# Attention outputs kept in SBUF, a shorter slot table, and first expert rows requested one stage earlier

### What is the reference?

```python
mod = (silu(c) @ wmod).reshape(2, 6, 1, 256)
sa, ca, ga, sb, cb, gb = (mod[:, i] for i in range(6))
ga, gb = (sign(z) * maximum(abs(z), 0.25) for z in (ga, gb))   # sign(0) = 1
h = layernorm(x) * (1 + ca) + sa
x = x + ga * (attention(h, W_qkv) @ W_o.T)
h = layernorm(x) * (1 + cb) + sb
e = argmax(h @ Wg + bg)                                         # per token
x = x + gb * (gelu(h @ W1[e] + b1[e]) @ W2[e] + b2[e])
```

### What was edited?

The attention results go to two SBUF buffers that outlive the stage: batch 0 to a new one, `early`, batch 1 over the values of batch 0 in `vall[0]`. The mixing stage transposes its tiles from there and writes the normalised rows back in place. `g.mod` is loaded at the end of attention, as its room serves as staging buffer before. A chunk's tokens are placed in the same round of vector steps as they are chosen, and `SCATTER` goes from 16 to 13 tiles. The slot tables hold one slot per partition and not all slots on each. Half of the tails are issued from ScalarE's queue. SyncE requests the rows of slots 0 and 1 at the end of the mixing stage, and slot 1 is transposed in the middle of slot 0's up product.

```diff
@@ attention, SyncE
-                sp.dma_start(g.mod[:], g.mod_rows...).then_inc(g.mix_in, 16)
...
-                    elif kind == "norm":
-                        sp.wait_ge(s_read, s_at["norm", r, a] + 1)
-                        sp.dma_start(g.att_rows[r, :, a * TPC:(a + 1) * TPC, :], on[:, a % 2, :, :]
-                                     ).then_inc(o_out[a % 2], 16)
                 sp.wait_ge(split, 3 * PAIRS)
                 store_part(2 * CHUNKS - 1)
-                for i in range(2):
-                    sp.wait_ge(o_out[i], 16 * NIT * CPB // 2)
+                sp.dma_start(g.mod[:], g.mod_rows...).then_inc(g.mix_in, 16)
@@ attention, VectorE
-                    if q >= 2:
-                        v.wait_ge(o_out[c % 2], q // 2 * 16)
-                    nc.vector.tensor_tensor(on[:, c % 2, :, :].rearrange("p t (j d) -> p t j d", j=G),
+                    rows, cols = (g.early, g.vall[0])[r // NG], r % NG * G * HD
+                    nc.vector.tensor_tensor(rows[:, c * TPC:(c + 1) * TPC, cols:cols + G * HD]
+                                            .rearrange("p t (j d) -> p t j d", j=G),
                                             sums[:, :, :, 0:HD],
...
+def load_slot(sp, g, i):
+    u = i % 2
+    r = sp.value_load(g.start[i:i + 1, 0:1], min_val=0, max_val=FILL)
+    sp.dma_start(g.ht[:, u, 0:TILES[i], :],
+                 g.sorted_h[bass.ds(r, TILES[i] * P), :].rearrange("(n p) d -> p n d", p=P)
+                 ).then_inc(g.h_in[u], 16)
+    e = sp.value_load(g.expert[i:i + 1, 0:1], min_val=0, max_val=E - 1)
+    sp.dma_start(g.b1c[:, u, :], g.b1_cols[bass.ds(e, 1)].rearrange("a p n -> p (a n)")).then_inc(g.h_in[u], 16)
@@ mixing
-        MIX, NORM, SCALED, TURN, GATE, SCATTER = 1, 2, 3, 6, 7, 4 * TPC
+        MIX, NORM, SCALED, TURN, GATE, SCATTER = 1, 2, 3, 6, 7, 3 * TPC + 1
-        COUNT = TPC + GATE + 6
+        COUNT = TPC + GATE + 4
...
-                load_at(0)
-                load_x(0)
-                for n in range(1, NAT):
-                    load_at(n)
-                    if n < NX - 1:
-                        load_x(n)
+                for n in range(NX - 1):
+                    load_x(n)
...
                 sp.wait_ge(tails_set, 1)
-                for e in range(E):
-                    r = sp.value_load(tails[0:1, e:e + 1], ...)
-                    sp.dma_start(g.sorted_h[bass.ds(r, TS), :]..., g.filler...).then_inc(tails_out, 16)
+                for e in range(E // 2):
+                    fill_tail(sp, e)
                 for i in range(NX):
                     sp.wait_ge(x1_out[i], 16 * len(range(i, NCH, NX)))
+                sp.wait_ge(tables_set, 2)
                 sp.wait_ge(tails_out, 16 * E)
+                sp.wait_ge(scattered, 16 * NT)
+                for i in range(2):
+                    load_slot(sp, g, i)
@@ mixing, TensorE
-                    if t == 0:
-                        pe.wait_ge(at_in[n % NAT], 16 * NG * (n // NAT + 1))
...
+                    if u >= COUNT and (u - COUNT) % TPC == 0:
+                        count((u - COUNT) // TPC)
                     if 0 <= u - GATE < NT:
                         gate(u - GATE)
                     if 0 <= u - TURN < NT:
                         turn(u - TURN)
-                    if u >= COUNT and (u - COUNT) % TPC == 0:
-                        count((u - COUNT) // TPC)
@@ mixing, ScalarE, behind the last tile
+                act.wait_ge(tails_set, 1)
+                for e in range(E // 2, E):
+                    fill_tail(act, e)
@@ mixing, VectorE
-                    if 7 <= k < 12 and 1 <= n <= NCH:
-                        put(n - 1, k - 7)
+                    if k >= 12 and 0 <= n < NCH:
+                        put(n, k - 12)
...
-                for u in range(NT + TPC + GATE + 4):
+                for u in range(NT + TPC + GATE + 1):
@@ experts, TensorE
+                        if i == 0 and f == FC // 2:
+                            turn_in(1)
...
                     up(i)
-                    if i + 1 < SLOTS:
+                    if 0 < i < SLOTS - 1:
                         turn_in(i + 1)
```

More of the change, by code:

```diff
@@ L803, in _ @@
                 nc.gpsimd.memset(ones[:], 1.0).then_inc(ones_set, 1)
-                nc.gpsimd.memset(vall[:, :, H * VC:VROW], 0.0).then_inc(vp_set, 1)
                 for b in range(B):
-                    nc.gpsimd.memset(vall[:, b * NT // B:(b + 1) * NT // B, 0:H * VC]
+                    nc.gpsimd.memset(vall[b][:, :, H * VC:VROW], 0.0).then_inc(vp_set, 1)
+                for b in range(B):
+                    nc.gpsimd.memset(vall[b][:, :, 0:H * VC]
                                      .rearrange("p n (h c) -> p n h c", c=VC)[:, :, :, HD], 1.0).then_inc(vp_set, 1)
@@ L921, in stage_attention @@
         o_copied, r_done = sem("o_copied"), sem("r_done")
-        o_out = [sem(f"o_out{i}") for i in range(2)]
         MOPS = 3
-        wst = sb("wst", [P, 2, PART])
+        wst = g.mod[:].rearrange("p b i d -> p (b i d)").rearrange("p (u n) -> p u n", u=2)
         wp2 = g.parts[:].rearrange("p b s n -> p (b s n)").rearrange("p (b s n) -> p b s n", b=2, s=2)
@@ L1315, in stage_mix, with fill_tail @@
         x1_v = g.x1_rows.rearrange("(n t p) d -> n p t d", p=P, t=TPC)
-        NS2 = SLOTS + 2
-        spare = [at[:, i].rearrange("p t d -> p (t d)") for i in range(NAT)]
         amount, units, more = sb("amount", [P, E]), sb("units", [P, E]), sb("more", [P, 1])
-        over = spare[1][:, 0:E * NT].rearrange("p (e n) -> p e n", e=E)
+        over = sb("over", [P, E, NT])
         both, first, shift = sb("both4", [P, 2, E]), sb("first", [P, 2, E]), sb("shift4", [P, 2, E])
         cum = sb("cum", [P, 2, 2, E])
[L1323 to L1326, removed]
+        past, come, inside, row = (sb(n, [P, 2, E]) for n in ("past", "come", "inside", "row4"))
+        pos, some, row_f, exp_f = (sb(n, [P, 2]) for n in ("pos", "some", "row_f", "exp_f"))
+        begin, whose = sb("begin", [P, 1]), sb("whose", [P, 1])
         tails = sb("tails", [P, E], i32)
+        tables_set = sem("tables_set4")
         dve, tails_set, tails_out = sem("dve4"), sem("tails_set"), sem("tails_out")
         region = g.const[:, C_REGION:C_REGION + E]
-        MIX, NORM, SCALED, TURN, GATE, SCATTER = 1, 2, 3, 6, 7, 4 * TPC
+        MIX, NORM, SCALED, TURN, GATE, SCATTER = 1, 2, 3, 6, 7, 3 * TPC + 1
         CHOSEN, PLACED = 6, 4
-        COUNT = TPC + GATE + 6
+        COUNT = TPC + GATE + 4
         def at_tile(u):
             return u // TPC, u % TPC
+        def fill_tail(queue, e):
+            r = queue.value_load(tails[0:1, e:e + 1], min_val=e * REGION, max_val=e * REGION + NTOK)
+            queue.dma_start(g.sorted_h[bass.ds(r, TS), :].rearrange("(n p) d -> p n d", p=P),
+                            g.filler[:].unsqueeze(1).to_broadcast([P, NB, ROW])).then_inc(tails_out, 16)
         with nc.Block() as block:
@@ L1475, in _ @@
                         act.wait_ge(scaled, w + 1)
-                        nc.scalar.activation(g.h2[:, w, 0:D], g.h2[:, w, 0:D], ACT.Copy,
+                        nc.scalar.activation(tile_rows(g, w)[:, 0:D], tile_rows(g, w)[:, 0:D], ACT.Copy,
                                              scale=rs[:, w % RING:w % RING + 1]).then_inc(rescaled, 1)
@@ L1506, in place_slots @@
                     link(nc.vector.tensor_tensor(amount[:], g.ends[:], region, ALU.subtract))
-                    link(nc.vector.tensor_tensor(over, amount[:].unsqueeze(2).to_broadcast([P, E, NT]),
+                    link(nc.vector.tensor_tensor(over[:], amount[:].unsqueeze(2).to_broadcast([P, E, NT]),
                                                  g.const[:, C_THR:C_THR + NT].unsqueeze(1).to_broadcast([P, E, NT]),
@@ L1511, in place_slots @@
                     nc.vector.tensor_reduce(both[:, 0, :], over[:, :, 1::2], AX.X, ALU.add)
-                    link(nc.vector.tensor_reduce(units[:], over, AX.X, ALU.add))
+                    link(nc.vector.tensor_reduce(units[:], over[:], AX.X, ALU.add))
                     link(nc.vector.scalar_tensor_tensor(both[:, 1, :], both[:, 0, :], -2.0, units[:], ALU.mult, ALU.add))
@@ L1537, in place_slots @@
[L1537 to L1547, removed]
-                    link(nc.vector.scalar_tensor_tensor(row_f[:, 0, :], begin[:], float(TS), row_f[:, 0, :], ALU.mult,
+                    shape = [P, 2, E]
@@ new lines, in place_slots @@
+                    pos_b = pos[:].unsqueeze(2).to_broadcast(shape)
+                    nc.vector.tensor_tensor(past[:], cum[:, j], pos_b, ALU.is_le)
+                    link(nc.vector.tensor_tensor(come[:], first[:], pos_b, ALU.is_le))
+                    link(nc.vector.tensor_tensor(inside[:], come[:], past[:], ALU.subtract))
+                    rank = g.const[:, C_RANK:C_RANK + E].unsqueeze(1).to_broadcast(shape)
+                    nc.vector.tensor_tensor(row[:], inside[:], shift[:], ALU.mult)
@@ new lines, in place_slots @@
+                    nc.vector.tensor_reduce(some[:], inside[:], AX.X, ALU.add)
```

(81 more changed lines are left out.)

90 lines of the change are left out of this document (30 added, 60 removed).

### What does the profiler show before the change?

How to read it: one execution, slowest core, us unless ns; L and a number is a source line. 1 busy time by engine, 2 the same in 40 slices (tenths; PEclk the granted TensorE clock), 3 DMA queues, 4 the chain that set the end, 5 groups by cost and what they waited for, 6 DMA issues and landing times. The chain is left out here.

```text
span 1259.4 us, 26492 instructions
## 1 busy us (share of the span) xinstructions
PE 1123.2 (89%) x9355; PEld 553.6 (44%) x9355; DVE 944.5 (75%) x1571; ACT 873.8 (69%) x1774; POOL 526.1 (42%) x859
## 2 busy tenths in 40 slices
PE   7888588899999999999999999999698089999995
PEld 4545222332333333333333333322287078999874
DVE  5656698898898999999999999990188346666653
ACT  3675246688788888888888888888465066666663
POOL 3000134555556656746656621110048524444532
PEclk9999688899899999999999999999798589999998
DMA  9897601141142161241241230000498632222210
GB/s 309 273 357 154 138 5 39 45 102 60 56 73 78 42 126 39 73 79 56 72 96 56 59 46 7 2 10 9 105 279 282 146 135 68 69 75 69 63 41 6
DMA packets 96194, 119.60 MB, mean 95 GB/s; under 512 B 30197, under 2 KB 79609, under 8 KB 94846
## 3 DMA queue, kind: packets, MB, share of 16 engines
q1 hardware_dynamic: 90786, 105.29, 30.9%
q0 software_dynamic: 5280, 12.61, 3.1%
HBM read 82.36 MB, written 37.07 MB: 95 GB/s over the span
## 5 line engine op out<-in xcount | busy, mean ns | idle before, releaser
L1167 DVE TENSOR_REDUCE part<-ps_s 128x2 f32<-128x1024 f32 (+2 forms) x576 | 636.6, 1159 | 62.6 <-PE ps_s L1032 41.9
L1129 ACT ACTIVATE pr<-ps_w 128x512 f32<-128x512 f32 (+2 forms) x1152 | 579.0, 578 | 136.7 <-PE ps_w L1057 129.8
L1057 PE MATMUL ps_w<-qh,kh 53*128 53x512 f16 (+3 forms) x1280 | 332.9, 356 | 21.4 <-DMA qh<-mrow 12.7
L1077 PE MATMUL ps_o<-pr,vall 128*32 128x512 f32 (+3 forms) x2560 | 306.4, 552 | 0.3
L1032 PE MATMUL ps_s<-kh,qh 51*128 51x512 f16 (+3 forms) x1280 | 268.2, 362 | 28.8 <-DVE part L1167 22.8
L1057 PEld LDWEIGHTS ps_w<-qh,kh 53*128 53x128 f16 x1280 | 96.8, 95 | 276.8 <-ACT pr L1129 223.1
L1212 POOL TENSOR_SCALAR_AFFINE_SELECT pr<-pr 128x512 f32<-128x512 f32 x128 | 80.3, 638 | 198.9 <-ACT pr L1129 198.0
L1250 POOL TENSOR_SCALAR wst<-wst,ffn 128x256 f32<-128x256 f32 x128 | 118.4, 925 | 100.2 <-ACT pr L1129 98.7
L1878 ACT ACTIVATE ge<-ps,b1c,ffn 128x256 f32<-128x256 f32 (+1 forms) x184 | 86.7, 520 | 81.7 <-PE ps L1823 80.9
L1901 DVE SCALAR_TENSOR_TENSOR gp<-ge,ffn,gp 128x512 f16<-128x512 f32 (+1 forms) x92 | 61.7, 670 | 93.5 <-ACT gp L1881 93.5
L1823 PE MATMUL ps<-hp,w1p 128*128 128x256 f16 (+1 forms) x1104 | 118.6, 263 | 5.9 <-DVE hp L1893 5.7
(11 more groups left out here) (224 smaller groups left out, 1109.9 us busy)
## 6 DMA issues: line engine op xcount, KB each, us to landing
w1p<-in_w_dram SPq DMA_DIRECT2D x8, 1024.0 KB, 8.9
w1p<-in_w SPq DMA_DIRECT2D x8, 1024.0 KB, 8.8
qk_rows<-parts SPq DMA_DIRECT2D x64, 128.0 KB, 4.0
wst<-in_w_dram SPq DMA_DIRECT2D x16, 512.0 KB, 4.3
wst<-in_w SPq DMA_DIRECT2D x16, 512.0 KB, 3.5
w_rows<-parts SPq DMA_DIRECT2D x16, 512.0 KB, 3.3
w2p<-w_rows SPq DMA_DIRECT2D x8, 1024.0 KB, 8.0
qh<-qk_rows SPq DMA_DIRECT2D x48, 128.0 KB
```

The source lines that it names most:

```text
L1057: mm = nc.tensor.matmul(ps_w[:, bank, n * w:(n + 1) * w], kh[r % 2][row:row + R_ALL, j % 2, kb * P:(kb + 1) * P], qh[r % 2][row:row + R_AL ...
L1077: mm = nc.tensor.matmul(ps_o[HW * j:HW * (j + 1), col:CH], vall[:, b * (S // P) + kb, at:at + HW], pr[:, (r * NS + s) % NPR, j, col:CH], s ...
L1129: nc.scalar.activation(pr[:, gs % NPR, j:j + h, col:CH], ps_w[:, n % NW, 0:h * w].rearrange("p (h q) -> p h q", h=h), ACT.Exp, scale=exp_s ...
L1167: nc.vector.tensor_reduce(into, ps_s[:, at % 2, :, 0:h * n].rearrange("p b (h k) -> p b h k", h=h), AX.X, ALU.max).then_inc(s_read, 1)
```

### What were the times without the change?

| what | profile of the kernel before |
|---|---|
| TensorE, VectorE, ScalarE, GpSimd busy | 89%, 75%, 69%, 42% |
| granted clock over the span | 0.946 |
| last attention result | 897.08 us |
| mixing stage, TensorE busy of 8 us in 921 to 929, 929 to 937, 937 to 945 | 8.00, 8.00, 8.00 at clock 1.00 |
| tails issued by SyncE | 980.12 to 989.41 us |
| last scatter issued by GpSimd | 991.53 us |
| DMA share, 984 to 988 and 988 to 992 | 1.08, 1.07 |
| expert stage opens on SyncE | 1000.73 us |
| first transpose of the expert stage | 1004.61 us |

### What happened to the run time?

The edit saved 1.1% of the run time.

The kernel after takes 1245.14 us (median of seven runs, 1241.51 to 1250.40), the kernel before 1257.33 us (seven runs, 1255.63 to 1265.38). The ratio is 0.9892, 95% interval 0.9862 to 0.9921: 12.2 us less. The profiled executions lie further apart, 1243.1 against 1259.4 us of span. Engine totals hardly move (TensorE 1120.9 us busy against 1123.2, VectorE 943.1 against 944.5), so the time came out of waits.

What follows compares the result with a forecast made beforehand. The prediction held attention's work and mixing's pace, with TensorE busy about 8 of every 8 us, unchanged. Gains of 7 + 3 + 1.5 + 3.5 = 15 us take 1257.3 to 1242 us, range 1232 to 1250.

Steps and rivals of the forecast that it cites:

- The sum of 15 us: Whole kernel: 7 at the first seam, 3 at mixing's end, 1.5 at the expert stage's opening, 3.5 between slots 0 and 1.
- The two seams: Where the change acts: from attention to mixing, 7 us, and from mixing into the expert stage; attention's work stays the same.
- the trip of the attention results through DRAM: Attention to mixing: without store and load, x's load comes last, at 902 instead of the first sum at 909; about 7 us.
- its pace should stay: Inside the mixing stage: TensorE is busy about 8 of every 8 us at full clock, so the pace was to stay unchanged.
- a shorter route that gives 1 us: End of mixing: the shorter route to slots removes one round of vector steps ahead of the tails, about 1 us.
- Tails: End of mixing, where SyncE waits 7.3 us for filler tails to land and 3.7 us for the close: 3 us gained in all.
- two issuing queues: End of mixing: tails and scatters fill the DMA engines together, so issuing from two queues brings little by itself.
- Scatters three tiles earlier: End of mixing: scatters issued three tiles earlier leave some 4 us less of them behind the last tile.
- The early requests: Expert stage's opening: the first two slots' rows land before it, but requests delay it; 1.5 gained of 4 us to first transpose.
- The early turn of slot 1: Expert stage: turning slot 1 halfway through slot 0 removes most of the gap from transpose to first product, 3.5 us.
- The way to the other side: Attention, some 870 us: running 2% longer, by clock or moved buffers, adds 17 us, ending at 1259; slower by over 1% 0.03.

### Why was the prediction right in its time and wrong about mixing?

The time, 1242 us against a measured 1245.1, and its direction held. The sum of 15 us held only in part: behind the attention stage the traces show 9.7 us. The two seams gave 15.9 us there (7.5 up to the first sum with x, 4.7 from the tails to the first transpose of the experts, 3.7 from there to the first down product), and mixing, whose pace the sum had unchanged, took 6.2 back. That the time came out so near is therefore in part luck. The profile of the kernel after shows mixing at its slowest, too: in three other profiles that keep the results in SBUF and the new order (with scatters at 16 tiles, with these and TensorE's counts late, and with the first slots' rows requested late) the stretch behind attention was 11.6 to 11.9 us shorter than before, which is nearer to the 12.2 of the medians.

**The main cause: the trip of the attention results through DRAM.** The prediction took 7 us for it, with x's load as what then comes last. Between the last attention result and the first sum with x the traces show 11.97 us before and 4.43 after, 7.5 us, and the sum does wait for x (2.46 us). With every result stored again, and the first four tiles read back, that stretch was 13.3 us, the kernel took 1252.15 us, and its ratio to the kernel before was 0.9991 (0.9969 to 1.0013) where the change has 0.9892 (the two ratios come from different sets of runs). In the traces putting the trip back cost 5.1 us behind attention (357.7 us against 352.6). So the trip is the largest single term, shown by putting it back. It isn't the whole gain: the 8.4 us between the tails and the first down product are gains too, and mixing's loss takes most of them.

**The step that failed: "its pace should stay", and a shorter route that gives 1 us.** The prediction read TensorE's 8.00 busy of 8 us as a limit that VectorE's order can't move. But mixing took 6.2 us longer from its first sum to the moment the tails are ready (76.06 us against 69.87; 73.8 to 74.8 in four other profiles with the new order, in which a chunk's tokens are placed in the round in which they are chosen). With scatters at 16 tiles and the new order it took 74.25 us; with the old order of counting and placing on top, 71.31, and the last 15 of its 31 steps between sums with x were back at 28.3 us, as before, against 29.8. Putting back TensorE's counts alone left them at 30.0. So the new order costs 2.9 us up to the tails, and the place of the counts in TensorE's step isn't what costs. TensorE was not full either: it was busy 7.84, 7.75 and 7.70 of 8 us from 912 to 936 us in the kernel after, and waited at the gate for rows that ScalarE had copied. That wait is in the kernel after from 925 to 954 us, then in the kernel before from 937 to 965 (total, times, longest):

```profile
PE ps_l L1420 <- ACT hT L1482: 1.5, 5, 0.5
PE ps_l L1420 <- ACT hT L1483: 0.6, 2, 0.4
```

The likely way is a collision on VectorE, whose rows ScalarE waits for: the cast of the slot numbers, up to 0.26 us in the old order while sums with x were still running, took 0.67 to 1.07 us in five of eight chunks, and ended with GpSimd's addition. The two longest, of 1.04 and 1.07 us, began 0.36 and 0.39 us ahead of the addition, beside a scatter of GpSimd. The old order collides too, at another product (0.41 to 0.80 us). Over the last 15 steps the short steps that collide took 1.8 us longer in the new order, and the pace differs by 1.5. That no run took the addition or the scatter away, and none moved VectorE's order alone, leaves the collision argued, not shown. The Trainium skill, SBUF — State Buffer, section Who interferes with whom, says that a VectorE instruction with two SBUF inputs, or one in a two-port mode, and a GpSimd instruction that reads SBUF block each other for the whole of the one that started first; the product of two SBUF tensors that ran from 941.48 to 942.15 us beside an addition from 941.42 to 942.09 agrees with it. The same product at 917.86 us, which also began some 0.06 us behind the start of an addition, took only 0.18 us, so the recorded starts don't tell which of the two has to wait.

Part of the rest may be the clock. The windows of the kernel after (granted clock is the third number from the right) show TensorE at 1.2 GHz soon after its busy time had fallen to 4.97 of 6 us, around the last sum at 954.0 us:

```profile
950.00:956.00 6.00, 4.97 (x40) 4.30 (x41) 5.40 (x23) 3.38 (x11) 5.09 (x7) 1.00 0.71 268
956.00:962.00 6.00, 3.92 (x25) 3.14 (x25) 4.70 (x24) 2.20 (x6) 5.01 (x7) 0.54 0.88 292
```

The kernel before, whose last sum is at 964.4 us, still has the full clock here:

```profile
956.00:962.00 6.00, 5.86 (x47) 5.09 (x46) 5.08 (x26) 4.18 (x15) 5.30 (x7) 1.00 1.06 333
962.00:968.00 6.00, 4.83 (x39) 3.64 (x37) 5.90 (x26) 3.77 (x13) 5.31 (x7) 1.00 0.98 308
```

The last tiles' chain of transpose, copy and gate took 12.8 us after the last sum (954.00 to 966.82, at a mean granted clock of 0.60) instead of 10.6 (964.36 to 975.00, at 0.74). With the old order and scatters at 16 it took 11.65 us at 0.64, so the clock isn't all of it. The step from 76.06 to 74.25 lies mostly in the first 16 steps (29.3 and 28.1 us), and a run with scatters at 13 tiles took 57.4 us from first to last sum, so it isn't the scatters. How much of the 1.4 us that are left between 71.31 and 69.87 is the clock, and how much the second scaling of W_o among the tiles (1.28 us on VectorE), no run separates.

**Tails.** The prediction gave the end of mixing 3 us in all, with little for two issuing queues. One us of it was the shorter route, which lost instead, as said. From the moment they are ready the tails landed 15.5 us later instead of 17.8, so 2.3 us came back there, against the 6.2 lost ahead of it. The 2.3 are not firm: in the kernel before with slot 1 turned early, one queue too, it was 16.7 us, and 14.8 to 15.8 in four more profiles with two queues. Scatters three tiles earlier did leave some 4 us less of them (the last one was issued 6.1 us after the tails were ready instead of 10.2 with 16 tiles), but the tails landed hardly sooner for it: 15.5 and 14.8 us after they were ready with 13 tiles, 15.5 to 15.8 with 16. The Trainium skill, Trainium Kernel Development and Optimization, section Key Constraints, says that all queues share the same 16 DMA engines and that issuing from several saves only issue time. Issue went from 9.3 to 5.6 us; no run put the new kernel's tails back on one queue, so what that alone brought stays open. The shorter slot table saved VectorE 3.7 us (978.92 to 988.34 us before, 970.96 to 976.63 after), but SyncE waited for the tails until 996.7 and 986.4 us, so nothing waited for the table in either kernel.

**The early requests were somewhat undersized.** The request of the first two slots' rows at the end of mixing was to delay the opening of the expert stage and to give 1.5 us. It does delay it, by some 1.5 us: the stage opens 5.5 us after the tails have landed instead of 4.0. The delay is no larger because the stage took 3.7 us to close before, with nothing of SyncE's outstanding, and the requests, done by 991.5 us, run through that time (SyncE's wait for the close is 0.2 us now). From the landing of the tails to the first transpose it is 5.5 us instead of 7.9, and with the requests put back into the expert stage 7.4: about 2 us. Slot 1's rows land at 992.7 us, just behind the opening and not ahead of it as predicted, which costs nothing, as their transpose runs at 1000.25.

**The early turn of slot 1** was taken at 3.5 us and is worth 3.7 in the kernel after and 4.5 alone in the kernel before (22.3 to 17.8 us from first transpose to first down product; the kernel took 1249.01 us, ratio 0.9957). The way was not quite the predicted one, the gap between slot 1's transpose and its first product. Alone, that product came 2.6 us sooner after the first transpose, and slot 1's 48 products took 5.41 us instead of 8.10, at a granted clock of 1.00 instead of 0.67. The sum held no term for the clock. ScalarE was busy 5.87 of 6 us beside these products, but nothing was lost behind them: from the first down product to the end it is 232.5 us with the early turn and 232.4 without.

**The way to the other side** was to be the attention stage running 2% longer. It did not, but it isn't steady: with one and the same attention code it ended at 897.1 and 890.3 us (the kernel before, and that with only slot 1 turned early), and at 890.4 to 898.1 in six profiles of the new code. The 6.6 us by which the two first profiles differ there go with the granted clock (0.91 against 0.96 from 300 to 340 us). Both clocks occur with both codes: 0.96 in the kernel before with only slot 1 turned early, which ended attention at 890.3 us, and 0.91 in the kernel after with the old order and scatters at 16, which ended it at 898.1. So nothing shows the 6.6 us to be the change's. They explain why the profiles lie 16 us apart, and such jumps why medians of few runs can't rank variants that differ by 3 us: the old order is 2.9 us shorter in the trace than the new one with the same scatters, but their ratios of 0.9907 (0.9877 to 0.9936) and 0.9939 (0.9918 to 0.9960) overlap.

### What carries over to other kernels?

A result that is stored at the end of one stage and loaded at the start of the next costs the landing of the store, the opening and the landing of the load, all in a row: here 7.5 us, which SBUF room bought back. Transfers asked for while a stage closes are partly free: the close took its 3 us anyway, and requests of nearly 5 us delayed the next stage by 1.5. And a shorter chain of steps on paper can be the slower one: where VectorE's short steps fall beside GpSimd's additions they can take as long as these, so look at their durations step by step before moving them. A busy share of 8.00 of 8 us on one engine does not say that another engine's order is free.

### What did the runs show of the hardware?

- A cast of 128x4 elements that took 0.25 us where it missed GpSimd's addition of 128x256 took 0.67 to 0.73 us beside one, and up to 1.07 us where it began beside a scatter and ended with the addition.
- The first two stages, some 890 us with the same instructions, ended 7 us apart from one execution to the next, with the granted clock at 0.91 or 0.96 in the same 40 us (300 to 340 us; the kernel before, and that with slot 1 turned early).
- A stage needed 3.0 to 3.7 us to close after the last transfer that SyncE waited for, and 0.2 us when SyncE was busy for those microseconds. What takes that time, no row of the trace shows.
